# Graph network kernel: four scatters in flight instead of six, and a fixed timetable for gathering and scanning the edge slabs

**Profile.** The page is one execution under the profiler, slowest core; times in us unless marked ns, Lnnn a source line. Parts: engine busy times, 40 slices in busy tenths (PEclk is TensorE's granted clock), DMA queues, the critical chain, the costliest instruction groups (busy, mean ns, idle before and its releaser), DMA issues. The chain is left out here.

```text
span 6738.3 us, 66421 instructions
## 1 busy us (share of the span) xinstructions
PE 4370.3 (65%) x21729; PEld 2785.0 (41%) x21729; DVE 4830.2 (72%) x9853; ACT 4457.7 (66%) x2943; POOL 3872.1 (57%) x3327
## 2 busy tenths in 40 slices
PE   0120117776666555687786877778777768888856
PEld 0110113333333223466675666667667621111245
DVE  9899995777776454875556765569755588888754
ACT  0000005999998666687786777878778758888765
POOL 0006777777777776777777777888888500000071
PEclk9555557888888777898898988999889955555688
DMA  9931006888886565698796988778878635555496
GB/s 411 428 155 0 0 7 227 298 291 301 301 293 247 211 221 196 218 302 272 224 285 179 302 269 238 277 242 291 281 247 281 229 125 220 215 222 227 162 328 213
DMA packets 523233, 1589.95 MB, mean 236 GB/s; under 512 B 148178, under 2 KB 207929, under 8 KB 493190
## 3 DMA queue, kind: packets, MB, share of 16 engines
q1 hardware_dynamic: 329082, 1408.51, 58.0%
q10 hardware_dynamic: 88332, 146.04, 6.4%
q0 software_dynamic: 105472, 31.16, 3.2%
HBM read 1046.14 MB, written 539.23 MB: 235 GB/s over the span
## 5 line engine op out<-in xcount | busy, mean ns | idle before, releaser
L1034 ACT ACTIVATE full<-ring 128x3136 fp32r<-128x3136 uint8 x731 | 1997.7, 2812 | 462.9 <-PE ps_all L876 306.6
L639 POOL DMA_INDIRECT mat_d<-cT,idxT x1563 | 1644.0, 1052 | 980.4 <-issue 473.6
L876 PE MATMUL ps_all<-full,TR 128*128 128x448 f32 x8232 | 1823.8, 380 | 333.1 <-DVE full L1488 217.1
L876 PEld LDWEIGHTS ps_all<-full,TR 128*128 128x128 f32 x8232 | 1583.5, 195 | 570.3 <-issue 192.9
L684 POOL DMA_INDIRECT two<-in_edge_attr,eid x1029 | 1300.9, 1264 | 400.9 <-issue 313.9
L827 PE MATMUL ps_all<-ring,T 128*64 128x448 f16 x8232 | 982.8, 403 | 592.6 <-ACT ring L1049 592.6
L827 PEld LDWEIGHTS ps_all<-ring,T 128*64 128x64 bf16 x8232 | 532.6, 125 | 1039.0 <-issue 427.2
L684 POOL DMA_INDIRECT ring<-in_edge_attr,eid x539 | 681.8, 1265 | 188.7 <-issue 163.8
L1487 DVE CAST full<-ring 128x1568 fp32r<-128x1568 uint8 x487 | 481.3, 988 | 375.7 <-PE ps_all L876 198.4
L1048 ACT ACTIVATE ring<-ring 128x3136 uint16<-128x3136 uint8 x197 | 553.5, 2809 | 281.7 <-DMA ring<-mat_d 150.9
L2204 POOL DMA_INDIRECT two<-seg_d,endI x49 | 87.7, 1790 | 1097.0 <-issue 1097.0
(11 more groups left out here) (419 smaller groups left out, 5498.8 us busy)
## 6 DMA issues: line engine op xcount, KB each, us to landing
ring<-mat_d SPq DMA_DIRECT2D x784, 784.0 KB, 6.1
mat_d<-ring SPq DMA_DIRECT2D x98, 1568.0 KB, 39.7
csum_d<-two SPq DMA_DIRECT2D x192, 784.0 KB
two<-csum_d SPq DMA_DIRECT2D x32, 3136.0 KB, 10.2
base_d<-two SPq DMA_DIRECT2D x49, 1568.0 KB
TR<-two_d SPq DMA_DIRECT2D x282, 256.0 KB
C<-csum_d SPq DMA_DIRECT2D x17, 3136.0 KB, 10.2
C<-base_d SPq DMA_DIRECT2D x49, 800.0 KB, 10.8
```

Source lines behind the costliest of these rows:

```text
L639: pool.indirect_dma_start(mat_d, bass.IndirectOffsetOnAxis(idxT[:, col:col + 1], 0), cT[:, col:col + 1], None).then_inc(s_at[k % LANES], 16)
L876: mm = pe.matmul(accs[:, j, 0:GW], parts.bitcast(F32R), full[:, m % WIDES, j * GW:(j + 1) * GW].bitcast(F32R), start=first, stop=True, ski ...
L1034: act.activation(to, own, ACT.Copy).then_inc(s_ha, 1)
```

**Starting point.**

| | us |
|---|---|
| Time, median of 3 runs (6732.74 to 6737.6) | 6733.74 |
| The profiled execution's own time | 6740.15 |
| Its span | 6738.3 |
| PE busy | 4370.3 |
| DVE busy | 4830.2 |
| ACT busy | 4457.7 |
| POOL busy | 3872.1 |

**Computes.**

```python
    def _L0_gnn_ref(h, W, b, w_ih, w_hh, b_ih, b_hh, src, dst, etypes):
        def step(feat, _):
            transformed = jnp.einsum('nd,khd->knh', feat, W) + b[:, None, :]
            msgs = transformed[etypes, src]
            a = jax.ops.segment_sum(msgs, dst, num_segments=num_nodes)
            feat = _gru_cell(a, feat, w_ih, w_hh, b_ih, b_hh)
            return (feat, None)
        feat, _ = jax.lax.scan(step, h, None, length=STEPS)
        return feat
...
    def _L3_gnn_ref(x, edge_index, edge_attr, u, batch, W1, b1, W2, b2):
        row = edge_index[0]
        seg_sum = jax.ops.segment_sum(edge_attr, row, num_segments=N)
        seg_max = jax.ops.segment_max(edge_attr, row, num_segments=N)
...
    h = jnp.maximum(_layernorm(x, axis=-1), 0.0)
    x = x + _L0_gnn_ref(h, L0_gnn_W, L0_gnn_b, L0_gnn_w_ih, L0_gnn_w_hh, L0_gnn_b_ih, L0_gnn_b_hh, src, dst, edge_type_4)
...
    h = jnp.maximum(_layernorm(x, axis=-1), 0.0)
    x = x + _L3_gnn_ref(h, edge_index, edge_attr_32, L3_gnn_u, batch0, L3_gnn_W1, L3_gnn_b1, L3_gnn_W2, L3_gnn_b2)
```

**Patch.** Four scatters may be in flight instead of six after the first 288, so a group of scatters is also declared done two scatters sooner. Scans follow a fixed timetable, one slab every 36 ticks: slabs 0 to 9 in the first of the later steps from tick 36 on, slabs 10 to 20 in the second and 21 to 31 in the third from tick 4 on, so that no slab's scan straddles gates. (Before, a slab was due every 78 us by an estimated clock, at least 34 ticks after the one ahead of it; slab 10 straddled the gates, and the last slab's scan began at tick 371 of the last step.) GpSimd begins slab 0 only when all the gates of the first step are done, slab 12 after those of the second and slab 23 after those of the third. The gathers of the messages of overfull edges (GATHERED) are put at other places in the stream.

```diff
--- before.py
+++ after.py
@@ -66,7 +66,7 @@
 SPEC = 24
 FIRST = 25
 LANES = 10
-SPARSE, FEW, AFLOAT = 288, 2, 6
+SPARSE, FEW, AFLOAT = 288, 2, 4
 QW = 1568
 NQ = NP // QW
 assert NCOL % GC > AFLOAT and SPARSE % GC == 0
@@ -207,28 +207,29 @@
 
 
 SLABS = 3
-SLAB_US, STEP_US, TICK_US, LATE_US = 78, 850, 1.97, 13
+OPENING = {1: (0, 10, 36), 2: (10, 11, 4), 3: (21, 11, 4)}
+SPACE = 2 * LUMPS + 4
 
 
 def slab_turns():
 
 
 
-    scans, stores, free = {}, {}, 2
-    for n in range(NS):
-        st, rest = divmod(max(LATE_US + SLAB_US * n, 0), STEP_US)
-        i = int(rest / TICK_US)
-        first = max(MPS * st + i if i < MPS else MPS * (st + 1) + 2, free)
-        for k in range(LUMPS):
-            scans[first + 2 * k] = (n, k)
-        free = first + 2 * LUMPS + 2
-        stores[free - 1] = n
+    scans, stores = {}, {}
+    for st, (lo, many, tick) in OPENING.items():
+        for n in range(lo, lo + many):
+            at = MPS * (st - 1) + tick + SPACE * (n - lo)
+            for k in range(LUMPS):
+                scans[at + 2 * k] = (n, k)
+            stores[at + 2 * LUMPS + 1] = n
+            assert at + 2 * LUMPS + 1 < MPS * st
     return scans, stores
 
 
 SCANS, STORES = slab_turns()
 assert len(SCANS) == NS * LUMPS and max(STORES) < MPS * (STEPS - 1)
-GATHERED = {(6, 0): 1, (16, 15): 2, (27, 0): 3}
+GATHERED = {(5, 20): 1, (16, 8): 2, (27, 8): 3}
+GATED = {0: 1, 12: 2, 23: 3}
 
 
 def node_rows(tile, rows):
@@ -650,6 +651,8 @@
                 for k in range(2):
                     pool.wait_ge(s_cso[k], 16 * (NB - 1) * NQ // 2)
                 for n in range(NS):
+                    if n in GATED:
+                        pool.wait_ge(s_h, NG * GATED[n])
                     if n == 1:
                         pool.wait_ge(s_us, PPS - 5)
                         pool.wait_ge(s_base, NB)
```

**Predicted.** GpSimd's stream of gathers was taken to bound the three later steps. The sum was 6734 + 69 + 11 + 5 - 3 - 15 = about 6801 us; predicted 6800 us, range 6720 to 6850.

**Outcome.** Run time went up by 3.6%.

The changed kernel takes 6980.28 us (median of 8 runs, 6973.86 to 6987.53) against 6739.61 us for the kernel before in the same session (8 runs): a ratio of 1.036, 95% interval 1.0349 to 1.0372. It is 241 us slower, where 61 us were forecast.

The account below looks back on a forecast made before the run.

Parts of the forecast that it names:

- an unbroken stream of GpSimd: Three later steps: GpSimd's gathers bound them, 2598 us from first to last, 81 us per slab, with VectorE's scans following.
- faster gathers: Gather stream of the later steps: less contention may give back some 15 us of gather time.
- the limit of four scatters afloat: First step: scatters waited only 39 times, 43.9 us, so fewer afloat cost perhaps 0 to 20 us; 5 us summed.
- The release two scatters sooner: First step: a group of scatters is released two scatters (2.5 us) sooner, credited with 3 us.
- The hold on slab 0: Start of the gathers: slab 0 waits until the first gates have written the features, so the stream begins 69 us later.
- the seven ticks: Last step: last slab scanned from tick 364 instead of 371, leaving seven more ticks behind it, about 11 us.

**Why the direction was right and the size wrong.**

The prediction had four steps: the gathers of the edge slabs are an unbroken stream of GpSimd that sets the end of the stage; holding its first slab until the first gates are done moves its start by 69 us; the last slab is scanned seven ticks sooner in the timetable and leaves about 11 us more work behind it; four scatters afloat in place of six cost about 5 us, less 3 us for groups of scatters released sooner. With 15 us allowed for faster gathers it gave 6801 us, 61 us slower. Measured were 6980.28 us, 241 us slower.

**The main cause is the limit of four scatters afloat.** Four afloat put alone into the kernel before made it 194 us slower (ratio 1.029, 1.0273 to 1.0307); the whole change with six afloat was 55 us slower (1.0086, 1.0069 to 1.0103). This is the term that was mis-sized: about 2 us net stood in the sum where 194 us were measured. The direction was not luck: without this term the sum was 65 us slower, where 55 us were measured.

**How that step failed.** The forecast read the scatters' 39 waits for landings with six afloat, 43.9 us in all, as a sign that landings hardly matter, and took a smaller allowance to cost a little more of the same. (A scatter lands when its write is done and signalled; "afloat" are those issued and not yet known to have landed.) But a total of waits at six afloat says only how many landings take longer than about six issues; it says nothing of those that take between four and six. GpSimd issues a scatter every 1.26 us when nothing holds it (0.96 us busy and 0.30 us of gap), so the allowance covers, by this estimate, some 7.6 us at six, 6.3 us at five and 5.0 us at four. While the first step is multiplying (from 1010 us on) the waits for landings were as follows, first the lines for six, five and four afloat, then for the changed kernel (total us, times, longest us):

```profile
POOL mat_d L639 <- DMA mat_d<-cT,idxT: 13.6, 26, 4.1
...
POOL mat_d L639 <- DMA mat_d<-cT,idxT: 119.3, 171, 4.3
...
POOL mat_d L639 <- DMA mat_d<-cT,idxT: 275.2, 231, 6.3
...
POOL mat_d L640 <- DMA mat_d<-cT,idxT: 263.7, 219, 4.6
```

The same beside the kernels' times:

| afloat | waits | us waited | last scatter starts at | kernel against before |
|---|---|---|---|---|
| 6 | 26 | 13.6 | 2666.5 us | |
| 5 | 171 | 119.3 | 2722.6 us | +54 us |
| 4, timetable kept | 231 | 275.2 | 2860.3 us | +194 us |

Many landings lie just under the old allowance, and the cost grows faster than evenly as it shrinks: 54 us for the first scatter taken away, 140 us for the second; the last scatter starts 56 us and 138 us later by the same two steps. The first 288 scatters are no model either: they run with only two afloat and waited only 13 times, 30 us, but between 500 and 900 us the DMA engines were busy 0.06 of the time, and between 1010 and 1500 us 0.77 of it:

```profile
500.00:900.00 400.00, 50.14 (x233) 41.56 (x233) 369.55 (x677) 20.48 (x40) 282.88 (x273) 0.51 0.06 0
...
1010.00:1500.00 490.00, 347.76 (x2530) 186.68 (x2532) 331.34 (x920) 396.72 (x171) 376.62 (x359) 0.80 0.77 271
```

(Kernel before; the last three columns are TensorE's granted clock, the DMA share and GB/s; the column ahead of them is GpSimd's busy time.) In the second stretch the changed kernel issued 317 scatters and other GpSimd operations, the kernel before 359. The Trainium skill, "DMA: Bandwidth & Descriptors", section "Anatomy of one DMA — SWDGE (gpsimd) path", puts the fixed part of such a transfer at about 2.0 us and mostly down to the confirmed write. The section "Latency and other measured facts" of the same page has HBM access at 0.2 us on average and 2 us at high load, with a smaller fixed cost where the load is light. The trace agrees in kind: between 540 and 900 us, with the DMA engines busy 0.02 of the time, two afloat were nearly enough (8 waits, 7.1 us, where an allowance of two covers some 2.5 us by the same estimate), and from 1010 us on, with shares of 0.55 to 0.83 in the kernel with five afloat, five were not. It does not agree in size: 231 waits with four afloat are for landings that took more than some 5.0 us, and the measured figure counts here. No run varied the DMA load alone, so that the load is what lengthens the landings is not shown.

**Why these waits reach the end.** Waiting does not simply add: over all scatters 249 us more of waits stand against 43 us fewer of issue gaps and 10 us less busy time, which leaves the 195 us that the last scatter is late. The first step's matrix blocks are loaded only once their groups of scatters are declared done, so later scatters mean later blocks. ScalarE's widening of the blocks waited for loads 349.2 us, where it had been 150.9 us (the pages' lines, before and after):

```profile
L1048 ACT ACTIVATE ring<-ring 128x3136 uint16<-128x3136 uint8 x197 | 553.5, 2809 | 281.7 <-DMA ring<-mat_d 150.9
...
L1051 ACT ACTIVATE ring<-ring 128x3136 uint16<-128x3136 uint8 x197 | 553.5, 2810 | 477.9 <-DMA ring<-mat_d 349.2
```

The first gates started 189.7 us later, at 2925.3 us. The gathers come behind the scatters on the same engine and, in the changed kernel, behind these gates as well, so everything later moved along. Without the hold it was the same: with four afloat put alone into the kernel before, the first gather started 188.3 us later.

**The release two scatters sooner** was no part of it: with four afloat put alone into the kernel before, and groups still released six scatters late, one run took 6942.15 us, against 6937.42 us (6929.29 to 6943.63) with the release two sooner. The 3 us credited for it do not show.

**The hold on slab 0 and the seven ticks were right.** From the last scatter to the first gather 113.9 us passed, against 49.7 us: 64 us where 69 us were forecast. From the last gather to the last gates it was 69.2 us against 58.7 us, 10.5 us where 11 us were forecast. From first to last gather it was 27.7 us less, where 15 us were allowed: waits for landings there fell from 63.3 to 45.8 us, and the gathers' busy time from 1982.7 to 1969.4 us. That allowance was a guess at less contention, and no run shows contention as the reason. With the whole change but six afloat the same pieces were 71 us for the later start, 17 us less for the gathers and 10 us more behind them; that is 64 us, as the profiled execution was late, and 55 us by the median of the runs.

**The stream of gathers is less unbroken than the prediction had it.** It was nearly so in the kernels before and after, and there the sum works: the waits for sums that VectorE corrects, which the prediction left out, took 7.9 and 17.7 us. But with the hold on slab 0 taken out again (six afloat), the kernel took 6766.52 us, 33 us less than with the hold, although the gathers began 72.6 us sooner: GpSimd then stood 42.7 us ahead of slab 3 for a sum that VectorE corrects behind the scan of slab 1. With the first scan also moved to tick 6 that wait went and the kernel took 6807.59 us, 51 us more than the kernel before in the same session: GpSimd was held 23.7 us at slab 12, by gates that began 28 us later than without that move, and 51.8 us at slab 13. The holds and corrections tie the stream to the timetable, and each of them bites once the stream runs ahead of it. So the timetable costs more than a delayed start. Of its 55 us, taking out the hold of slab 0 gave back 33 us. In the profile of what remains the first gather is 1.4 us sooner than in the kernel before, the stretch from first to last gather 16.3 us longer and the work behind it 10.7 us longer. How much of the 16.3 us is due to the spacing of the scans, and how much to the moved gathers of overfull edges, was not taken apart.

**What to carry to other kernels.**

Before you lower the number of transfers in flight, ask what the present waits leave unseen: a short total at six says nothing about four. Compare the time covered (transfers in flight times the unheld interval of issue) with landings under the same DMA load, and try one step down; here six, five and four cost 0, 54 and 194 us. When a stream bounds a stage, list every wait in it, those that are zero now too, since a start moved earlier is lost at the next of them that is tied to another engine's timetable.

**What was not expected of the hardware.**

A scatter of one byte from each of 128 partitions, issued by GpSimd to HBM, often needs over 5 us to land (an estimate: four issues of 1.26 us). These are the waits of the changed kernel with four afloat (the first three scatters of the table still had an allowance of two):

| stretch, us | DMA share | scatters | waits for a landing | us waited |
|---|---|---|---|---|
| 900 to 1010 | 0.04 | 85 | 0 | 0 |
| 1010 to 1500 | 0.76 | 302 | 74 | 77.8 |
| 1500 to 2000 | 0.74 | 316 | 61 | 77.3 |
| 2000 to 2500 | 0.52 | 337 | 56 | 69.0 |
| 2500 to 2900 | 0.54 | 238 | 28 | 39.6 |

Slow landings come with busy DMA engines, but the share alone does not give their number: a share of 0.52 goes with waits at 17% of the scatters, one of 0.76 at 25%.

With two afloat at the start, 23.0 of the 29.4 us of waits fell between 500 and 540 us, in 5 waits. There the DMA engines were busy 0.48 of the time while they moved 1 GB/s. A single wait of that stretch was 10.5 us long, and no run here shows what held it.
